# A gated delta-rule layer: the state update by pairs of heads in one ring of PSUM banks

## What was changed

The steps SE and SO, their two banks and their five semaphores are gone. Per pair of heads there are five kinds of step, E0, ES, KS, E1 and AO, each with its own place in ORDER and its own bank or banks of a ring that now has 8. ScalarE and VectorE read two heads at a time where the values lie side by side. The squares of the outputs go by pairs as well. The transposes of the feed-forward weights, which used the two fixed banks at the start, go through the ring (WT). To make room, laneT becomes a part of laneX, and eps0, eps1 and qse change size.

```diff
-NRING = 6
+TAKES = {"FU": 2, "MX": 2, "GR": 2, "WT": 3, "KS": 2}
+NRING = 8
...
-        eps0 = sb("eps0", [P, 5, P])
-        eps1 = sb("eps1", [P, 2, P])
+        eps0 = sb("eps0", [P, 2, 2, P])
+        eps1 = sb("eps1", [P, 2, 2, P])
...
 # TensorE
-                if kind == "SE":
-                        if n or not zero(i):
-                            pe.wait_ge(s_er, cnt(i, len(E_SLOTS), n))
...
-                            ins = mm(BE[:, 0:P], tri(NT * h), values(0, h), start=True, stop=True)
-                            ins = mm(BE[:, P:2 * P], Kt[:, h - h % 2:h - h % 2 + 2, :].rearrange("p h d -> p (h d)"),
-                                     eps0[:, h % 5, :], start=True, stop=True)
-                            ins = mm(BE[:, 2 * P:3 * P], tri(NT * h + 1), values(1, h), start=True, stop=True)
-                            ins = mm(BE[:, 3 * P:4 * P], att(NT * h), eps0[:, h % 5, :], start=True, stop=True)
-                if kind == "SO":
...
-                            for w in range(2):
-                                ins = mm(BO[:, w * P:(w + 1) * P], KQ[:, h // 2, w, P:2 * P], Sb[:, h % 2, :],
-                                         start=True, stop=True)
-                            ins = mm(BO[:, 3 * P:4 * P], att(NT * h + 1), eps1[:, h % 2, :], start=True, stop=True)
+                if kind == "E0":
+                    b = take("E0", a)
...
+                    for n in range(2):
+                        h = 2 * a + n
+                        ins = mm(b[:, n * P:(n + 1) * P], tri(NT * h), values(0, h), start=True, stop=True)
+                if kind == "ES":
+                    pe.wait_ge(*emptied(i, "E0", a))
...
+                    for n in range(2):
+                        mm(b[krows(n), 0:P], Kt[:, 2 * a + n, :], eps0[:, a % 2, n, :], start=True, stop=True)
+                    for n in range(2):
+                        ins = mm(b[:, (n + 1) * P:(n + 2) * P], att(NT * (2 * a + n)), eps0[:, a % 2, n, :],
+                                 start=True, stop=True)
+                if kind == "KS":
+                    banks = [take("KS", a, n) for n in range(2)]
+                    pe.wait_ge(s_st, cnt(i, NP, a + 1))
+                    for w in range(2):
+                        for n in range(2):
+                            ins = mm(banks[n][:, w * P:(w + 1) * P], KQ[krows(n), a, w, P:2 * P], Sb[krows(n), a % 2, :],
+                                     start=True, stop=True)
...
+                if kind == "E1":
+                    for n in range(2):
+                        pe.wait_ge(*emptied(i, "KS", a, n))
+                        ... mm(b[:, n * P:(n + 1) * P], tri(NT * h + 1), values(1, h), start=True, stop=True)
+                if kind == "AO":
+                    pe.wait_ge(*emptied(i, "E1", a))
+                        ... mm(b[:, n * P:(n + 1) * P], att(NT * (2 * a + n) + 1), eps1[:, a % 2, n, :], ...)
 # ScalarE: before four 128x128 copies a head in SE, now per pair
+                if kind in ("E0", "E1"):
+                    nc.scalar.activation(eps[:, a % 2, :, :].rearrange("p n d -> p (n d)"), b[:, 0:2 * P], ACT.Copy)
+                if kind == "ES":
+                    nc.scalar.activation(Sb[:, a % 2, :], b[:, 0:P], ACT.Copy).then_inc(s_st, 1)
+                    nc.scalar.activation(pair(0, a).rearrange("p n d -> p (n d)"), b[:, P:3 * P], ACT.Copy, scale=-1.0)
 # VectorE: before three 128x128 operations a head in SO
+                if kind == "KSr":
+                    for n in range(2):
+                        nc.vector.scalar_tensor_tensor(
+                            with_slot(h, QSE + h % 4), bank("KS", a, n)[:, 0:2 * P].rearrange("p (w d) -> p w d", w=2),
+                            eG3[:, batch[0] % 3, NH + h:NH + h + 1], with_slot(h, NIL), ALU.mult, ALU.subtract)
+                if kind == "AOr":
+                    nc.vector.tensor_tensor(pair(1, a), VQ[:, q:q + 2, :],
+                                            bank("AO", a)[:, 0:2 * P].rearrange("p (n d) -> p n d", n=2), ALU.add)
...
 # ORDER, one stretch of batch 3
-    KTr.1.3 SE.4.3 WO.2.2 MZr.2.3 SE.5.3 SO.5.3 MX.2.3 SE.6.3 SO.6.3 GP.5.2 MZ2r.1.3 HT.0.3 SE.7.3 SO.7.3 OT.3.2
+    MZ.2.3 KTr.1.3 E0.0.3 E0r.0.3 WO.2.2 MZr.2.3 ES.0.3 ESr.0.3 MX.2.3 E0.1.3 E0r.1.3 KS.0.3 KSr.0.3 GP.5.2 MZ2r.1.3
+    HT.0.3 ES.1.3 ESr.1.3 E1.0.3 E1r.0.3 OT.3.2 OT.4.2 OTr.3.2 E0.2.3 E0r.2.3 OTr.4.2 MY2r.2.3 XR.0.2 GPr.5.2 KS.1.3
```

More of the change, by code:

```diff
@@ L70 @@
[L70 to L74, removed]
@@ new lines @@
+    VPs.1.0 VPr.4.0 VPs.2.0 VT.0.0 VPs.3.0 QKt.3.1 GC.0.1 GCr.0.1 VPt.4.0 VPs.4.0 FW.0.0 VT.1.0 VTr.0.0 VTr.1.0 VT.3.0
+    DD.1.1 VP.5.0 VTr.3.0 QKt.4.1 VP.0.1 LLOAD.0.0 VPr.5.0 VPt.5.0 QT.0.1 QTr.0.1 VT.2.0 VPs.5.0 FW.1.0 QN.0.1 KW.2.1
+    QKs.2.1 VP.1.1 VPr.0.1 QT.1.1 VTr.2.0 QT.2.1 QKs.3.1 VT.5.0 VTr.5.0 KW.6.0 FW.2.0 VPr.1.1 DDr.1.1 QTr.1.1 KW.3.1
+    QK.5.1 LANEP.0.0 LANEP.1.0 LANEP.2.0 LANEP.3.0 QKr.5.1 KT.1.0 LANEP.4.0 VT.4.0 QTr.2.1 VPt.1.1 QKs.4.1 WT.0.0
+    WTr.0.0 LANEP.5.0 LANEP.6.0 LANEP.7.0 KW.4.1 STORE.0.0 VP.2.1 TSTORE.0.0 KTr.1.0 VTr.4.0 VPr.2.1 VP.3.1 FU.0.0
@@ new lines @@
+    HT.1.0 XQ.0.1 HTr.0.0 KTr.0.1 E0.4.0 E0r.4.0 HTr.1.0 KS.3.0 KSr.3.0 AO.2.0 AOr.2.0 GP.0.0 VPs.4.1 ES.4.0 ESr.4.0
+    E1.3.0 E1r.3.0 SQ.2.0 VPt.5.1 GPr.0.0 LANEP.4.1 VTr.3.1 GP.1.0 KT.1.1 OS.0.0 XQr.0.1 E0.5.0 E0r.5.0 KS.4.0 KSr.4.0
+    AO.3.0 AOr.3.0 FU.0.1 VPs.5.1 GPr.1.0 LN2.0.2 ES.5.0 ESr.5.0 E1.4.0 E1r.4.0 SQ.3.0 KTr.1.1 FUr.0.1 OG.0.0 GP.2.0
+    VT.2.1 GPr.2.0 LANEP.5.1 OS.1.0 LANEP.6.1 LANEP.7.1 KS.5.0 KSr.5.0 AO.4.0 AOr.4.0 GP.3.0 FUm.0.1 VTr.2.1 OG.1.0
+    E1.5.0 E1r.5.0 SQ.4.0 GPr.3.0 OG.2.0 GP.4.0 VT.5.1 VTr.5.1 OG.3.0 FU.1.1 FUr.1.1 FUm.1.1 AO.5.0 AOr.5.0 OT.0.0
@@ new lines @@
+    VPt.0.3 LANEP.7.2 VTr.4.2 GRr.0.3 GRr.1.3 GR.1.3 FU.1.2 FUr.1.2 QKs.4.3 FUm.1.2 STORE.0.2 DD.3.3 DDg.4.3 VPs.0.3
+    VPs.1.3 QK.5.3 GRr.2.3 QN.3.3 GRr.3.3 QKr.5.3 QKt.5.3 QKs.5.3 SSr.1.3 YO.0.1 WO.0.1 CJ.1.3 GR.2.3 GRr.4.3 GRr.5.3
+    DDr.3.3 GR.3.3 QT.4.3 OT.2.1 DD.4.3 GRr.6.3 OTr.2.1 QTr.4.3 GRr.7.3 VT.0.3 QN.4.3 DDg.5.3 DDr.4.3 QT.5.3 QTr.5.3
+    QN.5.3 SSr.2.3 CJ.2.3 GR.4.3 TSTORE.0.2 VTr.0.3 FETCH.0.2 DD.5.3 DDr.5.3 GR.5.3 GRr.8.3 GRr.9.3 GRr.10.3 GRr.11.3
+    TFETCH.0.2 MY.0.2 MYr.0.2 WO.1.1 MY.1.2 MZ.0.2 XR.0.1 MYr.1.2 LOUT.0.3 MZr.0.2 VP.3.3 MZ.1.2 MY2.0.2 MZr.1.2 WO.2.1
@@ new lines @@
+    AOr.1.2 OTr.5.1 TSTORE.0.3 VT.1.3 ES.3.2 ESr.3.2 E1.2.2 E1r.2.2 SQ.1.2 VP.5.3 E0.4.2 E0r.4.2 KS.3.2 KSr.3.2 AO.2.2
+    AOr.2.2 WO.4.1 ES.4.2 ESr.4.2 E1.3.2 E1r.3.2 SQ.2.2 KT.0.3 VTr.1.3 KTr.0.3 VPs.3.3 HT.1.2 HTr.1.2 OS.0.2 E0.5.2
+    E0r.5.2 GP.0.2 VPr.5.3 VT.3.3 KS.4.2 KSr.4.2 AO.3.2 AOr.3.2 VTr.3.3 XQ.0.3 VPt.5.3 GP.1.2 XQr.0.3 ES.5.2 ESr.5.2
+    E1.4.2 E1r.4.2 SQ.3.2 FETCH.0.3 VT.2.3 GPr.0.2 WO.5.1 YOr.0.1 GPr.1.2 FU.0.3 FUr.0.3 KS.5.2 KSr.5.2 AO.4.2 AOr.4.2
+    FUm.0.3 VPs.4.3 OG.0.2 GP.2.2 E1.5.2 E1r.5.2 SQ.4.2 VTr.2.3 KW.6.3 GPr.2.2 GP.3.2 FU.1.3 AO.5.2 AOr.5.2 FUr.1.3
@@ new lines @@
+    KSr.1.3 AO.0.3 AOr.0.3 VT.4.3 ES.2.3 ESr.2.3 E1.1.3 E1r.1.3 SQ.0.3 OG.5.2 VTr.4.3 MZ2.2.3 MZ2r.2.3 E0.3.3 E0r.3.3
+    KS.2.3 KSr.2.3 AO.1.3 AOr.1.3 WO.3.2 ES.3.3 ESr.3.3 E1.2.3 E1r.2.3 SQ.1.3 GP.0.3 OT.5.2 GPr.0.3 OTr.5.2 HTr.0.3
+    E0.4.3 E0r.4.3 HT.1.3 KS.3.3 KSr.3.3 AO.2.3 AOr.2.3 WO.4.2 ES.4.3 ESr.4.3 E1.3.3 E1r.3.3 SQ.2.3 GP.1.3 OS.0.3 E0.5.3
+    E0r.5.3 WO.5.2 GPr.1.3 KS.4.3 KSr.4.3 AO.3.3 AOr.3.3 GP.2.3 OG.0.3 ES.5.3 ESr.5.3 E1.4.3 E1r.4.3 SQ.3.3 GPr.2.3
+    GP.3.3 HTr.1.3 OS.1.3 YOr.0.2 OG.1.3 OT.0.3 KS.5.3 KSr.5.3 AO.4.3 AOr.4.3 GPr.3.3 OTr.0.3 GP.4.3 OT.1.3 E1.5.3
@@ L262, in build @@
         Kt = sb("Kt", [P, NH, DK])
-        V2 = sb("V2", [P, 2, NT, NH, P])
+        NV = 2 * NT * NH
+        VQ = sb("VQ", [P, NV + 5, P])
+        V2 = VQ[:, 0:NV, :].rearrange("p (b t h) d -> p b t h d", b=2, t=NT)
+        QSE, NIL = NV, NV + 4
         laneA = sb("laneA", [P, BLK, BLK])
-        laneT = sb("laneT", [P, 256])
         laneX = sb("laneX", [P, BLK, BLK])
+        laneT = laneX[:, 0:8, :].rearrange("p j i -> p (j i)")
         Ys = sb("Ys", [P, GU, BLK])
@@ L444, in krows, with pair, with_slot @@
             return slice(DK * (h % 2), DK * (h % 2) + DK)
-        def stage(k, lag):
-            h = k - lag
-            return h if 0 <= h < NH else None
-        E_SLOTS = list(range(3, NH + 7))
-        O_SLOTS = list(range(5, NH + 7))
+        def pair(t, p):
+            return V2[:, par(), t, 2 * p:2 * p + 2, :]
+        def with_slot(h, slot):
+            v = par() * NT * NH + NH + h
+            return VQ[:, v:slot + 1:slot - v, :]
         x_v = x.rearrange("b (t p) d -> b p t d", p=P)
@@ L619, in _ @@
                         pool.wait_ge(s_lin, cnt(i, 1, 1) * 16)
+                        if not zero(i):
+                            pool.wait_ge(s_tout, i * 16)
                         hold(pool)
@@ L812, in _ @@
-                if kind == "SQ":
-                    h = stage(a, 8)
-                    if h is not None:
-                        out_squares(i, h)
-                if kind == "OSQ":
```

(104 more changed lines are left out.)

259 lines of the change are left out of this document (77 added, 182 removed).

## The program it belongs to

```python
def step(S, inp):
    qt, kt, vt, bt, gt = inp
    S = S * jnp.exp(gt)[..., None, None]
    kv = jnp.einsum('bhk,bhkv->bhv', kt, S)
    delta = (vt - kv) * bt[..., None]
    S = S + jnp.einsum('bhk,bhv->bhkv', kt, delta)
    ot = jnp.einsum('bhk,bhkv->bhv', qt, S)
    return (S, ot)
...
x = x + gated_delta_net(xn) + ffn(xn)
```

## Where the time went without the edit

| what | value |
|---|---|
| median of the runs | 428.1 us |
| span of the profiled execution, slowest core (its own time) | 434.0 us |
| spans of the eight cores | 415.4 to 434.0 us |
| TensorE busy | 374.9 us (86%), 3287 matmul instructions |
| VectorE busy | 326.3 us (75%), 892 |
| ScalarE busy | 296.6 us (68%), 885 |
| GpSimd busy | 225.6 us (52%), 338 |
| chain that ended last, by engine | PE 40%, POOL 26%, DVE 15%, DMA 7%, issue 7% |
| VectorE reading a 128x256 f32 tile from the ring (line 1006) | 476 ns, 96 times |
| VectorE reading a 128x128 f32 tile from bank_o (line 1055) | 348 ns, 48 times |

### One profiled run, no edit

How to read it: one execution, slowest core, us unless ns; L and a number is a source line. 1 busy time by engine, 2 the same in 40 slices (tenths; PEclk the granted TensorE clock), 3 DMA queues, 4 the chain that set the end, 5 groups by cost and what they waited for, 6 DMA issues and landing times.

```text
span 434.0 us, 9580 instructions; the slowest of 8 cores (415.4 to 434.0 us)
## 1 busy us (share of the span) xinstructions
PE 374.9 (86%) x3287; PEld 292.1 (67%) x3287; DVE 326.3 (75%) x892; ACT 296.6 (68%) x885; POOL 225.6 (52%) x338
## 2 busy tenths in 40 slices
PE   2786775475888997999999999998999995999997
PEld 0654454253647984878776887676789983789977
DVE  5599999998899876977999688998866353713354
ACT  1498657484747797586986767995485784556784
POOL 2125658986542889611443478789328884100031
PEclk9999996778999999988888888888888999579999
DMA  4820030003304000240000300003420007000000
GB/s 90 203 79 2 1 74 2 0 0 81 62 4 84 0 2 2 65 64 27 2 1 6 68 3 0 2 1 85 76 59 2 1 2 151 3 2 2 2 25 14
DMA packets 46065, 14.62 MB, mean 34 GB/s; under 512 B 39008, under 2 KB 44448, under 8 KB 46016
## 3 DMA queue, kind: packets, MB, share of 16 engines
q1 hardware_dynamic: 46016, 14.00, 15.3%
HBM read 9.14 MB, written 4.85 MB: 32 GB/s over the span
## 4 chain that ended last, share of the span: by engine, by line
PE 40%; POOL 26%; DVE 15%; DMA 7%; issue 7%; SPq 3%; ACT 2%; DVEq 0%; POOLq 0%; ACTq 0%
POOL laneA L629 11%; POOL laneT L626 11%; DVE KQ L906 6%; PE ring L1397 4%; PE ring L1232 4%; DVE UP L1006 3%; DMA laneA<-to_lanes 3%; PE bank_o L1358 3%; PE ring L1213 2%; PE ring L1379 2%; DMA to_lanes<-UP 2%; PE ring L1371 2%; PE ring L1195 2%; PE ring L1176 2%; POOL gm L604 2%
## 5 line engine op out<-in xcount | busy, mean ns | idle before, releaser
L604 POOL TENSOR_TENSOR gm<-gparts,mle 128x512 fp32r<-128x512 f32 x48 | 49.6, 1054 | 63.3 <-PE ring L1167 38.6
L629 POOL TENSOR_TENSOR laneA<-laneA,laneT 96x30 f32<-96x30 f32 (+14 forms) x120 | 62.9, 524 | 9.4
L626 POOL TENSOR_TENSOR laneT<-laneA 96x30 f32<-96x30 f32 (+14 forms) x120 | 60.9, 508 | 8.9
L906 DVE SCALAR_TENSOR_TENSOR vc<-ring,cvv,vc 128x255 f32<-128x255 f32 (+1 forms) x144 | 57.8, 471 | 4.3 <-ACT vc L739 4.1
L906 DVE SCALAR_TENSOR_TENSOR KQ<-ring,ckq,KQ 128x255 f32<-128x255 f32 (+1 forms) x144 | 57.9, 471 | 3.5 <-ACT KQ L716 3.0
L641 POOL TENSOR_TENSOR rO<-ov,mhalf 128x8 f32<-128x8 f32 x12 | 19.7, 1640 | 69.5 <-DVE ov L1067 69.2
L1055 DVE SCALAR_TENSOR_TENSOR V<-bank_o,eG,V 128x128 f32<-128x128 f32 x48 | 16.7, 348 | 47.8 <-PE bank_o L1363 34.6
L1006 DVE SCALAR_TENSOR_TENSOR UP<-ring,cj,decays 128x256 f32<-128x256 f32 x96 | 39.2, 476 | 2.5 <-PE ring L1195 2.2
L1371 PE MATMUL ring<-negm,identb 128*128 128x512 bf16 x96 | 30.4, 442 | 7.5 <-DVE KQ L906 4.7
L801 ACT ACTIVATE eps<-bank_e 128x128 f32<-128x128 f32 x48 | 13.3, 277 | 28.8 <-PE bank_e L1344 19.5
L1079 DVE SCALAR_TENSOR_TENSOR V<-V,rO,ring 128x128 f32<-128x128 f32 x96 | 26.4, 339 | 7.5 <-POOL rO L641 7.2
(11 more groups left out here) (165 smaller groups left out, 1058.4 us busy)
## 6 DMA issues: line engine op xcount, KB each, us to landing
to_lanes<-UP SPq DMA_DIRECT2D x16, 96.0 KB, 2.7
laneA<-to_lanes SPq DMA_DIRECT2D x4, 384.0 KB, 3.3
from_lanes<-laneA SPq DMA_DIRECT2D x4, 384.0 KB, 3.0
UP<-from_lanes SPq DMA_DIRECT2D x16, 96.0 KB, 3.5
turned_lanes<-laneX SPq DMA_DIRECT2D x4, 288.0 KB
N<-turned_lanes SPq DMA_DIRECT2D x12, 96.0 KB, 3.6
wv<-in_L_attn_Wv_dram SPq DMA_DIRECT2D x1, 768.0 KB, 6.3
wo<-in_L_attn_Wo_dram SPq DMA_DIRECT2D x1, 768.0 KB, 7.6
```

What stands on the lines that cost most here:

```text
L604: ins = nc.gpsimd.tensor_tensor(out=gm[:, n, :, :, :], in0=bc(gparts[:, n, :, 2 * a:2 * a + 2].rearrange("p t h -> p h t"), 3, P), in1=mle ...
L626: link(nc.gpsimd.tensor_tensor(t, A[:, 0:m, j:j + 1].broadcast_to([LANES, m, n]), A[:, j:j + 1, j + 1:BLK].broadcast_to([LANES, m, n]), AL ...
L629: link(nc.gpsimd.tensor_tensor(w, w, t, ALU.add))
L906: ins = nc.vector.scalar_tensor_tensor(acc[:, n, s:T], src[:, n * T:n * T + T - s], wt(n)[:, TAPS - 1 - s:TAPS - s], acc[:, n, s:T], ALU.m ...
```

## Timing with the edit

Run time went up by 1.5%.

The changed kernel took 432.2 us (median of 4 runs, 430.7 to 434.4) beside 426.6 us (4 runs, 424.5 to 428.7) for the kernel before: ratio 1.0149, 95% interval 1.0093 to 1.0205, so slower by 1.5%. Measured again later, beside 17 runs of the kernel before, the ratio was 1.0201 (1.0135 to 1.0266). Medians here are of all runs; the ratios leave out the slow executions, in which the cores of one die are over 1% longer at a lower clock.

What follows compares the result with a forecast made beforehand. TensorE was taken to bound the kernel most of the time from 200 us on; of 16 us saved, 12 lay on the path, other terms left at nothing, giving 416 us, range 405 to 427.

Steps and rivals of the forecast that it cites:

- the 12 us that were to be saved: Saving counted on the path: 4.9 us in batch 1, 4 in batch 3, 2 in batch 2, 1 in batch 0.
- From 200 us on TensorE is what the kernel waits for: From 200 us: TensorE busy 39.12 of 40 us in batch 1's state update, 31.12 of 34 in the last stretch.
- The 4.9 us counted for that batch: Batch 1's state update, 200 to 240 us: 4 us saved at full clock, 4.9 at the granted 0.81.
- Halving the key, query and state products saves 16 us: State update: key and query products fall from 21 us to half, state products from 10.6 to 5.3; 4 us a batch.
- The shared ring's new waits: New waits for ring banks, set against wider evictions and TensorE running further ahead; together left at nothing.
- Reading two heads at a time: Wider evictions on ScalarE and VectorE: some 15 us less work on each, mostly slack.
- Eight banks let TensorE run further ahead: Shared ring of eight banks: TensorE gets further ahead; set against new waits for banks and left at nothing.
- the second triangular product standing for two VectorE reads: Strongest way to lose: 24 pairs x 0.95 = 23 us outweigh the 16 saved, giving 435 us; slower overall 0.10.

## Review

### Why the prediction was wrong

The change cost 1.5% (432.2 us against 426.6; 2.0% when measured again) where 416 us and faster were forecast. Two things went wrong: the 12 us that were to be saved did not come, and a loss of 5.6 us (8.0 when measured again) came in their place.

**The main cause of the loss is TensorE's clock.** The changed kernel reaches waits earlier that other engines end, stands there, and goes on at half the granted clock (1.2 instead of 2.4 GHz), above all in the joins, in which it puts the last batch's triangular inverses together from 32x32 blocks. With idle-time products put into these gaps, and nothing else changed, it took 425.9 us beside 434.8 for the unaltered version and 426.8 for the kernel before: the fillers took back 8.9 us, all of the loss. Of the two profiled executions the slowest core took 19.2 us from the start of the last joins to the first triangular product without fillers and 11.7 with them, and that is the whole difference of their spans. The kernel before gained nothing from three or five fillers at the same place (ratios 1.001 and 0.9998).

Point by point:

- *From 200 us on TensorE is what the kernel waits for, and VectorE and ScalarE have slack.* This was read from a core that ran at a granted 0.81 from 183 to 342 us, with TensorE busy 39.1 of 40 us in the second batch's state update. On a core at full clock TensorE was busy 37.4 us there and VectorE 37.9, and after the change 36.9 and 36.8. The 4.9 us counted for that batch took the low clock for a property of the stage. Where TensorE did get ahead it met the solved blocks of GpSimd and its DMA, which come no earlier: on one core the joins of the last batch began at 360.0 us after and 359.5 before.
- *Halving the key, query and state products saves 16 us, 4 us a batch.* This is the step that failed first. The busy time of these products did fall, on one core from 48.6 to 27.7 us, and two halves do start together. But the first two products behind each change between full and half array start 0.20 us apart instead of 0.11; with four changes a pair of heads that is some 0.7 us, against 0.67 us that the halves save. From each product's start to the next one, the last batch's state update held TensorE 21.4 us with the products back at full size; with the halves it was 19.8, and 20.6 with the slow steps into them, and 19.7 in the kernel before. So the halves are worth 0.8 us there, not 4, and nothing in the second and third batch. The Trainium skill, TensorEngine Tiling (Array Packing), Tiling Modes, says that changing the tiling mode drains TensorE; the 0.20 us steps agree with that.
- *The shared ring's new waits come to nothing.* Wrong by 1.7 us in the last batch: pairs and ring with full products took 21.4 us where the single heads took 19.7, and 1.5 us of that were attention products that waited. In the second batch the same pairs and ring gained 1.3 us (20.1 where the single heads took 21.4), so over the kernel these terms nearly cancel. Together with the halves the state update of all four batches held TensorE 84.4 us where the kernel before took 84.3: the 12 us on the path became about none, before any clock is counted.
- *Reading two heads at a time takes some 15 us each from ScalarE and VectorE, mostly slack.* VectorE and ScalarE lost 8 and 12 us of busy time on one core (10 and 13 between the slowest cores). What that was worth in time no run here parts from the rest.
- *Eight banks let TensorE run further ahead, set at nothing.* This is the term that turned the forecast around, and it has a price. On one core TensorE stood 4.9 us ahead of the last joins before and 4.4 after. Before, that was one gap of 4.2 us with 5.7 us of work behind it and a last gap of 0.7; the clock fell behind the long gap, at 352 us, and was back at 358, before the joins began. After, more of that work had been done early, and the second gap of 2.2 us came straight ahead of the joins. The granted clock was half from 361 to 378 us there, and 1.00 before. From the joins to the first triangular product it took 19.1 us on this core and 10.9 before. The prediction took the full clock for the stretch without asking what would keep it. Whether the two more banks or the new order of steps moved the work ahead was not tried apart.
- *It could lose by the second triangular product standing for two VectorE reads, 23 us.* That did not happen: these products idled 0.8 us in the whole kernel. That this rival's price, 435 us, lies near the measured time is chance.

The time is that of the slowest of eight cores, but the loss is not one core's: in the second measurement the median core took 428.1 us, 421.0 with the fillers and 419.1 in the kernel before. The kernel before also has cores that fall to half clock at the same place, five of eight in its profiled execution, and three that do not (415.4 to 419.5 us, and 425.0 for the one that falls with no other disturbance); in the changed kernel seven of eight cores did for 13 us or more, in its second measurement four for 14 us or more. What stays open: why some cores fall and others do not, one even behind a stand of 2.8 us; fillers at the end alone, which were not tried (fillers in front alone gave 431.8 us); and the halves alone, without pairs in the shared ring.

### What to carry to other kernels

Count a matmul on half the array by its block: each change of shape costs TensorE about a tenth of a us on two products, so blocks of four and two pairs of halves won nothing here; longer blocks, with halves of several pairs of heads grouped, were not tried. Before reading a stage as the limit, look at the clock that its core was granted. When work is taken from TensorE in a stage that another engine ends, look in the trace at where it will stand and what follows: a gap straight ahead of a dense stretch can cost more than the work removed. Idle-time products in that gap are a cheap test of it, and here a cure; the slowest core decides, so look at the clock of all eight.

### What the runs showed of the hardware

- Half clock behind short gaps: in the changed kernel stands of 2.0 to 4.7 us ahead of the last joins went with half clock for 7 to 20 us on all eight cores. On core 0 TensorE was busy 19.98 of 20 us by the trace meanwhile, not quite half of it with blocks of 32x32 and 64x64; the clock came back at 378 us, behind 1.8 us of products of 128x128, while eight such products at 361.5 us had not been followed by a rise. One core of the version with three fillers stood 2.8 us and kept its clock. The Trainium skill, TensorE: Matmul & The Clock Gate, Part 1, says that the throttled state is the default and activity releases it; the fall behind the gaps, 2.18 us and then 0.57 granted on core 0, agrees. Why the clock stayed low for so long with TensorE busy is not shown by these runs.
- A change between full and half array, 128 columns of f32 at full clock: 0.20 us for each of the first two products (0.16 for the second pair of column halves), 0.11 for any other; within the halves the pairs follow after 0.11 us and the two of a pair after 7 ns.
- Twenty-one products of 128x512 that nobody reads, 4.7 us of TensorE time, made the kernel 8.9 us faster together with fifteen in front.
